# Two attention score passes in one round: the first pass of an image beside the second pass of the image before it

**Trace summary.** One profiled execution on the slowest core, in us unless ns is written; L12 is line 12 of the kernel. 1 busy time (PEld: TensorE's weight loads), 2 busy tenths in 40 slices (PEclk: granted clock), 3 DMA queues, 4 the chain that ended last, 5 costly groups with the idle time before them and its releaser, 6 DMA issues.

```text
span 1360.4 us, 26122 instructions
## 1 busy us (share of the span) xinstructions
PE 1025.7 (75%) x7883; PEld 741.6 (55%) x7884; DVE 695.9 (51%) x1719; ACT 466.4 (34%) x912; POOL 588.9 (43%) x673
## 2 busy tenths in 40 slices
PE   5586677688767778777776641499999999999950
PEld 4454434444444444444443321388888899988840
DVE  3962245655554565554555538434444444444427
ACT  2243243344444344444343320233333333333300
POOL 4155100544433544433444473345555555555420
PEclk8798677788787788787788765599999999999975
DMA  7000102112222211121221221022222222222129
GB/s 202 1 1 0 39 25 71 58 54 67 73 74 67 78 48 59 64 78 62 78 79 47 78 76 11 16 65 74 70 69 69 73 66 73 69 73 69 39 67 327
DMA packets 85311, 92.15 MB, mean 68 GB/s; under 512 B 18929, under 2 KB 77585, under 8 KB 85137
## 3 DMA queue, kind: packets, MB, share of 16 engines
q1 hardware_dynamic: 74560, 68.48, 15.8%
q0 software_dynamic: 8400, 22.32, 5.2%
q10 hardware_dynamic: 2304, 0.78, 0.3%
HBM read 51.70 MB, written 27.00 MB: 58 GB/s over the span
## 4 chain that ended last, share of the span: by engine, by line
PE 59%; DVE 13%; SPq 7%; issue 6%; ACT 5%; DMA 4%; POOL 3%; ACTq 1%; DVEq 0%; POOLq 0%
PE acc L1792 15%; PE big L1782 15%; SPq L436 5%; PE big L1609 5%; PE acc L1651 5%; PE py L1660 4%; PE acc L1586 3%; DMA work<-work 2%; PE px L1562 2%; DVE work L1170 2%; PE px L1570 2%; DVE work L1193 2%; ACT expert_w L873 1%; PE py L1676 1%; ACT work L848 1%
## 5 line engine op out<-in xcount | busy, mean ns | idle before, releaser
L1792 PE MATMUL acc<-expert_w,work 128*128 x1872 | 213.6, 275 | 4.9 <-DVE work L1377 4.9
L957 ACT ACTIVATE work<-big,work 128x256 f32<-128x256 f32 x312 | 122.1, 475 | 276.2 <-DVE work L1377 236.8
L1782 PE MATMUL big<-work,expert_w 128*128 128x256 f16 x1872 | 214.1, 275 | 2.9 <-ACT work L950 2.9
L1782 PEld LDWEIGHTS big<-work,expert_w 128*128 x1872 | 184.6, 99 | 26.3 <-issue 3.4
L1792 PEld LDWEIGHTS acc<-expert_w,work 128*128 128x128 f16 x1872 | 182.9, 99 | 26.9 <-issue 5.2
L1170 DVE TENSOR_REDUCE work<-big 128x4 f32<-128x1024 f32 x128 | 151.7, 1220 | 68.1 <-PE big L1609 67.8
L1609 PE MATMUL big<-work 50*128 50x256 f16 (+1 forms) x1024 | 113.1, 333 | 79.0 <-DVE work L1170 44.9
L1388 DVE SCALAR_TENSOR_TENSOR work<-acc,work 128x256 f32<-128x256 f32 x78 | 29.5, 419 | 193.0 <-PE acc L1792 193.0
L1609 PEld LDWEIGHTS big<-work 50*128 50x128 f16 (+1 forms) x1024 | 39.6, 106 | 161.1 <-DVE work L1170 66.0
L690 POOL DMA_INDIRECT y_rows<-work,sidx x78 | 99.6, 1277 | 47.5 <-POOL sidx L687 33.9
L1190 DVE STREAM_TRANSPOSE work<-acc 128x512 f32<-128x512 f32 x32 | 22.9, 717 | 156.6 <-PE acc L1651 156.6
(11 more groups left out here) (312 smaller groups left out, 1637.2 us busy)
## 6 DMA issues: line engine op xcount, KB each, us to landing
work<-in_L_ffn_W SPq DMA_DIRECT2D x32, 512.0 KB, 4.4
work<-expert_w SPq DMA_DIRECT2D x192, 64.0 KB, 2.6
work<-y_rows SPq DMA_DIRECT2D x32, 256.0 KB, 4.1
h_rows<-work SPq DMA_DIRECT2D x16, 256.0 KB, 2.2
x_rows<-expert_w SPq DMA_DIRECT2D x16, 256.0 KB, 2.3
m_rows<-work SPq DMA_DIRECT2D x16, 256.0 KB, 2.2
mats<-h_rows SPq DMA_DIRECT2D x32, 128.0 KB, 2.2
expert_w<-in_x SPq DMA_DIRECT2D x3, 1024.0 KB, 21.5
```

What stands on the lines that cost most here:

```text
L957: last = s.activation(hf[:, f, :], big[:, half, k * TT:(k + 1) * TT], ACT.Gelu_apprx_tanh, bias=b1e[:, bass.ds(e * FC + f, 1)], scale=1.0 ...
L1782: last = t_.matmul(dst, w[:, bass.ds(e * (NC * F) + (c * F + f * P), P)], x[:, c, :], start=(n == 0 and c == 0), stop=(n == 2 and c == NC ...
L1792: last = t_.matmul(acc[:, 2 * t, :], x[:, f, t * P:(t + 1) * P], w[:, bass.ds(e * (FC * D) + f * D, D)], start=(f == 0 and n == 0), stop=( ...
```

**Old kernel.**

| what | before |
|---|---|
| time, median of 3 runs (lowest to highest) | 1365.49 us (1364.27 to 1365.74) |
| the profiled execution: its time, its span | 1362.12 us, 1360.4 us |
| PE busy, share of the span | 1025.7 us, 75% |
| DVE busy | 695.9 us, 51% |
| ACT busy | 466.4 us, 34% |
| POOL busy | 588.9 us, 43% |
| chain that ended last | PE 59%, DVE 13%, SP queue 7%, issue 6%, ACT 5%, DMA 4% |

**Reference program.**

```python
h = _layernorm(x, ln1_g, ln1_b)
q = (h @ Wq).reshape(Bb, Ss, H, Dh)      # Ss = 256 tokens, H = 16 heads, Dh = 16
k = (h @ Wk).reshape(Bb, Ss, H, Dh)
v = (h @ Wv).reshape(Bb, Ss, H, Dh)
scores = jnp.einsum('bqhd,bkhd->bhqk', q, k) / jnp.sqrt(jnp.float32(Dh))
attn = jax.nn.softmax(scores, axis=-1)
ctx = jnp.einsum('bhqk,bkhd->bqhd', attn, v).reshape(Bb, Ss, Dd)
x = x + ctx @ Wo
```

**Change tried.** A round now holds the second pass of image i and the first pass of image i+1, step by step beside each other; `big[:, 0]` belongs to the first pass and `big[:, 1]` to the second. The maxima go back in two halves of four steps each. The stacks are interleaved in the partitions (every fourth row, 64 rows deep with zeros), come in three sets, and take 7 DMAs an image in place of 12. Expert weights are loaded in four pieces an image in place of two. All rounds are unrolled, and the first three stand between the last images of the DWT. Several small tiles moved (transposed maxima from `big` to `px`, the q projection from `acc` to `py`, temporaries into `expert_w`).

```diff
-        for i in range(-3, 4):
-            image_round(i, i % 2)
-        with eng.Fori(2, 6) as j:
-            image_round(2 * j, 0)
-            image_round(2 * j + 1, 1)
-        for i in range(12, B + 2):
-            image_round(i, i % 2)
+    FIRST_ROUND, LAST_ROUND = -5, B + 2
...
-    DWT_REST += [("out", n) for n in range(10, 16)]
+    DWT_REST += [("out", 10), ("out", 11), ("round", -5), ("out", 12), ("round", -4), ("out", 13), ("out", 14), ("round", -3), ("out", 15)]
+    LATER_ROUNDS = range(-2, LAST_ROUND + 1)
...
+        def stack(dst, b, src, landed):
+
+            sp.dma_start(dst[b::4].rearrange("p s q -> p (s q)"), src).then_inc(landed.sem, 16)
...
+        def maximum_rows(i, half):
+            negmT_ready.wait(sp, i, half + 1)
+            sp.dma_start(qst[i % 3][3::32].rearrange("p s q -> p (s q)")[:, half * 1024:(half + 1) * 1024], negmT).then_inc(neg_in.sem, 16)
...
+        def maximum(i, u):
+            s_written.wait(dve, i, u + 1)
+            v.tensor_reduce(mx[:, :, :, u].rearrange("p c r -> p r c"), big[:, 0, :].rearrange("p (r c k) -> p r c k", r=2, c=NS), AX.X, ALU.max,
+                            negate=True).then_inc(max_done.sem, 1)
...
+        def first_scores(i, s):
+            if s == 0:
+                k_in.wait(pe, i, 3)
+                q_in.wait(pe, i, 4)
+                max_done.prior(pe, i, 8)
+            else:
+                max_done.wait(pe, i, s)
+            s_written.sig(scores(big[:, 0, :], s, qst[i % 3], kst[i % 3]))
+
+        def second_scores(i, s):
+            if s % 4 == 0:
+                neg_in.wait(pe, i, s // 4 + 1)
+            if s == 0:
+                exp_done.prior(pe, i, 8)
+            else:
+                exp_done.wait(pe, i, s)
+            p_written.sig(scores(big[:, 1, :], s, kst[i % 3], qst[i % 3]))
...
+        def image_round(i):
+            n1, n2, n3, n4, c1, c2, c3 = i + 1, i + 2, i + 3, i + 4, i - 1, i - 2, i - 3
+            for s in range(8):
+                if is_image(i):
+                    second_scores(i, s)
+                if is_image(n1):
+                    first_scores(n1, s)
+                if s == 0:
+                    if is_image(i):
+                        maximum_rows(i, 1)
+                    if is_image(c3):
+                        router_logits(c3)
+                if s == 1:
+                    if is_image(c1):
+                        context(c1, 3)
+                    if is_image(n3):
+                        splat_sums(n3)
+                if s == 2:
+                    if is_image(i):
+                        values(i)
+                    if is_image(n3):
+                        splat_states(n3)
+                if s == 3:
+                    if is_image(i):
+                        context(i, 0)
+                    if is_image(c1):
+                        output_projection(c1, 0)
+                    if is_image(n2):
+                        attention_input(n2)
+                if s == 4:
+                    if is_image(c1):
+                        output_projection(c1, 1)
+                    if is_image(n2):
+                        project_k(n2)
+                    if is_image(n1):
+                        maximum_rows(n1, 0)
+                if s == 5:
+                    if is_image(n2):
+                        project_q(n2)
+                    if is_image(n4):
+                        front_turned(n4)
+                    if is_image(i):
+                        context(i, 1)
+                if s == 6:
+                    if is_image(n4):
+                        splat_products(n4)
+                if s == 7:
+                    if is_image(i):
+                        context(i, 2)
+                    if is_image(c2):
+                        router_tokens(c2)
+                    if is_image(n3):
+                        splat_output(n3)
```

More of the change, by code:

```diff
@@ L71, in wait, with prior @@
         self.await_(eng, (i + self.opened) * (self.per * self.unit) + n * self.unit, alone)
[L73 to L77, removed]
+    def prior(self, eng, i, n, back=1):
+        if i >= back:
+            eng.wait_ge(self.sem, (i - back) * (self.per * self.unit) + n * self.unit)
     def wait_before(self, eng, i, n, alone=None):
@@ L170, in build @@
     bandw = a1(B * 4).rearrange("p (i r) -> p i r", r=4)
-    assert used[0] <= 3 * E * NC * F // 2
+    LATE = 2 * NC * F // 2
+    assert used[0] <= 3 * E * NC * F // 2 - 2 * LATE // 2
+    late = [arena1[:, (n + 1) * E * NC * F // 2 - LATE:(n + 1) * E * NC * F // 2] for n in range(3)]
     rec_all = arena1[:, 3 * E * NC * F // 2:]
@@ L191, in build @@
     at_fixed = at[0]
[L192 to L200, removed]
+    t0, t0T, h2 = (v3(late[2][:, n * 512:(n + 1) * 512], 2) for n in range(3))
+    affT, zs = late[2][0:K, 1536:1792], late[2][0:K, 1792:2048]
+    qk_hi, qk_lo = late[0][:, 0:512].bitcast(F16), late[0][:, 512:1024].bitcast(F16)
+    hn = v3(late[1][:, 0:512], 2)
+    hhT = [v3(wk(512), 2) for _ in range(3)]
+    mT = v3(wk(512), 2)
+    h_t = mT
+    qst = [v3(wk(1024).bitcast(F16), 8) for _ in range(3)]
+    kst = [v3(wk(1024).bitcast(F16), 8) for _ in range(3)]
     vext = wk(1024).rearrange("p (c h e) -> p c h e", c=NS, h=H)
@@ new lines, in stacks @@
+        def stacks(i):
+            k, q = kst[i % 3], qst[i % 3]
+            p_written.prior(sp, i, 8, back=3)
+            neg_in.prior(sp, i, 2, back=3)
+            sp.dma_start(q[3::32].rearrange("p s q -> p (s q)"), k[7::32].rearrange("p s q -> p (s q)")).then_inc(q_in.sem, 16)
+            k_hi.wait(sp, i, 1)
+            stack(k, 0, qk_hi[:, 512:1024], k_in)
+            stack(k, 2, qk_hi[:, 512:1024], k_in)
+            k_lo.wait(sp, i, 1)
+            stack(k, 1, qk_lo[:, 512:1024], k_in)
+            q_hi.wait(sp, i, 1)
+            stack(q, 0, qk_hi[:, 0:512], q_in)
+            stack(q, 1, qk_hi[:, 0:512], q_in)
+            q_lo.wait(sp, i, 1)
+            stack(q, 2, qk_lo[:, 0:512], q_in)
@@ L479, in _ @@
+        for i in range(FIRST_ROUND, LAST_ROUND + 1):
+            image_round(i)
         for c in (*c_in, y_free, res_in):
@@ L631, in weights @@
         def weights(c, n, hi, lo):
[L633 to L639, removed]
+            raw = wraw[n % 2]
+            w_ld[n].wait(pool, c, 1)
@@ new lines, in weights @@
+            part_ = slice(c * 1024 + (n % 2) * 512, c * 1024 + (n % 2 + 1) * 512)
+            g.tensor_tensor(raw, raw, wscale[:].broadcast_to([P, 512]), ALU.mult).then_inc(w_hi.sem, 1)
+            w_hi.wait(pool, c, 2 * n + 1)
+            if (c, n) == (B - 2 * NC, 0):
+                h2_stored.wait(pool, B - 1, 1)
+                x3_ready.wait(pool, B - 1, 1)
+                q_in.wait(pool, B - 1, 4)
+                k_in.wait(pool, B - 1, 3)
+                outp_psum.wait(pool, B - 1, 1)
+                hnT_psum.wait(pool, B - 1, 1)
@@ L640, in weights, with image_round @@
+            if (c, n) == (B - NC, 0):
+                pv_done.wait(pool, B - 1, 4)
             g.tensor_copy(hi[:, part_], raw).then_inc(w_hi.sem, 1)
[L641 removed]
+            w_hi.wait(pool, c, 2 * n + 2)
             if n == 2:
[L643 to L644 removed]
+                x4_stored.wait(pool, c, 1)
+                m0_ready.wait(pool, c, 1)
             g.tensor_tensor(lo[:, part_], raw, hi[:, part_], ALU.subtract).then_inc(w_lo.sem, 1)
[L647 to L649 removed]
+        def image_round(i):
+            if is_image(i + 2):
+                back_scales(i + 2)
+            if is_image(i - 2):
@@ L661, in _ @@
+            if is_image(i + 5):
+                front_scales(i + 5)
         for n in range(B):
+            if n == B - NB:
+                image_round(-5)
             pool.wait_ge(bandw_ready, n // NB + 1)
@@ L665, in _ @@
             ins.then_inc(z_ready_w, 1)
-        run_rounds(pool, image_round)
+        for i in range(-4, LAST_ROUND + 1):
+            image_round(i)
         pool.wait_ge(img_done_pe, 1)
@@ L841, in attention_input @@
             rstd_b.wait(act, i, 2)
-            logit_psum.prior(act, i, 1, back=4)
+            hnT_psum.prior(act, i, 1)
             hn_ready.sig(normed(hn, h2, rstdb[:, 2:4], nbb[:, 2:4]))
@@ L846, in turned_input @@
             hnT_psum.wait(act, i, 1)
+            v_psum.prior(act, i, 1, back=3)
             for c in range(NC):
-                last = s.activation(hhT[:, c, :], px[:, c * 256:(c + 1) * 256], ACT.Identity,
+                last = s.activation(hhT[i % 3][:, c, :], px[:, c * 256:(c + 1) * 256], ACT.Identity,
                                     bias=b1[:, c:c + 1], scale=g1[:, c:c + 1])
@@ L927, in image_round @@
                 probabilities(i, 6)
+            if is_image(c1):
+                expert_tokens(c1)
+            if is_image(i):
                 probabilities(i, 7)
-            if c_:
-                expert_tokens(i - 1)
-        run_rounds(act, image_round)
+            if is_image(n4):
+                affinities(n4)
+        for kind, n in DWT_REST:
+            if kind == "in":
```

(185 more changed lines are left out.)

360 lines of the change are left out of this document (137 added, 223 removed).

**Outcome.** The kernel now needs 9.0% less time.

The changed kernel takes 1241.83 us (median of 4 runs, 1240.32 to 1242.97) where the kernel before takes 1365.32 us: a ratio of 0.9096, 95% interval 0.908 to 0.9112, or 123.5 us less. The forecast was 1260 us, with 1225 to 1315 as its range.

A forecast was written before the change was run, and what follows sets the result against it. The prediction took the order of work, with PE standing still, as the bound. Score stage 15 x 31.5 + 42 = 514.5 us, 100 less than 614.5, and scores 5 us earlier: 1365.5 - 105, about 1260 us; 8 in 10 within 1225 to 1315.

The forecast's parts named there:

- the order, not an engine: Score stage: no engine is full (PE works 29.7 of 40 us); eight reductions, then eight exponentials, with PE standing between.
- The return of the maxima: Score stage: PE stands still while maxima come back through a DMA; after the change they have half a round.
- The 12 stack DMAs ahead of them on the queue: DMA queue of the maxima: 12 stack DMAs ahead of them become 7 and lie behind them.
- PE's own work is then the limit: Score rounds after the change: PE's work sets the round, 29.7 us at clock 0.79, about 27 us at 0.87.
- The size of a round, 31.5 us: Score round after the change: about 27 us of PE work plus 4.5 us of remaining waits.
- as PE waits less, the clock should rise: PE's granted clock in the score stage: from 0.79 to about 0.87, hardly to the expert stage's 1.00.
- 23.5 us at full clock: PE's work in a score round: 29.7 us at clock 0.79 would be 23.5 us at full clock.
- The 4.5 us allowed for waits: Score round: 4.5 us of PE waits remain, from in-order work, one buffer a pass, and shared px and py.
- The 15 full rounds of 31.5 us: Score stage: of 17 rounds in place of 16, 15 are full and take 31.5 us each.
- The two ends of one pass each: Score stage: the first and last of 17 rounds hold one pass only, about 21 us each, 42 us together.
- Rounds inside the DWT should start the scores some 5 us earlier: Start of the score stage: rounds placed inside the DWT bring it forward by some 5 us.
- The way to the other side: Score steps: PE waits 1.5 us in each of eight, rounds of 42 us, about 1420 us; slower by over 0.2%: 0.10.

**Why the prediction was right, and in which steps it was not.**

The main cause: PE went through its work in a fixed order and stood still 10.2 of 40.2 us a round; with the second pass of one image beside the first pass of the next it stands still 3.1 of 31.4 us. That is 7.1 of the 8.8 us by which a round became shorter; the rest is PE's work, done 1.6 us faster. Over the 15 rounds from the first copy of the values (ScalarE makes one a round) to the last 139.0 us went (588.2 to 449.2 us), and the one round more of the longer pipeline takes 15.8 us back. That gives 123.2 us, beside 123.5 us measured (1365.32 to 1241.83 us).

- What bounds the kernel: the forecast said the order, not an engine. This held. Unrolling the old kernel without other changes took 1364.87 us beside 1363.87 us; the medians of the score matmul, the reduction and the exponential fell by at most 1.5%.
- The return of the maxima (split on VectorE, transposes, copy, DMA into the stacked queries) was said to be exposed before and hidden after. It held but for its transposes, for which PE still stands 1.5 us a round until the PSUM tile `px` is free, and it is the smaller part: with the return left out of the old kernel 35 us go (1329.21 us); with the return laid open again in the changed one some 48 us come back (1287.42 us). The other 76 us stay with the rest of the change: in that kernel PE waits for nothing but the return in the steady rounds, where the old one waited 3.1 us an image for reductions and 4.1 us for four short dependent pairs. These two were not told apart, and the interleaving was not run by itself.
- "The 12 stack DMAs ahead of them on the queue" were eight: four of the twelve went out behind the maxima's DMA already. The eight held that DMA back 1.0 us in the round traced; in the changed kernel it goes out 0.03 us after its copy. The step held in kind, and is about 1 us a round inside the return.
- That PE's own work is then the limit held: halving the contraction of the q, k and v projections took some 39 us off the changed kernel (the round 31.4 to 28.6 us), taking the maxima over half of the keys, which spares VectorE 4.2 us a round, only some 13 us (30.7 us).
- The size of a round, 31.5 us, was met (31.4 us), but by luck: two errors cancel. The step that failed is "as PE waits less, the clock should rise", to about 0.87 and 27 us of work: the clock was 0.82, 0.80 before, and the work 28.4 us. The forecast's own working, 23.5 us at full clock, gives 28.6 us at 0.82, so the clock is the whole of that error. The 4.5 us allowed for waits were 3.1 us, about half of them for an exponential and half for `px`.
- The 15 full rounds of 31.5 us were sized too long: from the first round's copy of the values to the last one's they average 29.9 us, since pieces of other images are missing at either end. That is 23 us of the sum. The two ends of one pass each, taken as 42 us, measured 491.3 - 449.2 = 42.1 us.
- "Rounds inside the DWT should start the scores some 5 us earlier" failed: scores start at 170.5 us, 170.6 us before. With all rounds put behind the DWT the kernel takes 1239.79 us, the same. What these rounds save behind the DWT they cost inside it: its last image is done at 153 us in place of 129 us.
- Together: 23 us more gained, 5 us less at the start and 1 us less behind the scores give 17 of the 18 us between the forecast 1260 us and the measured 1242 us.
- The way to the other side, 1.5 us of waiting in each of eight steps for the single buffer of a pass, which would have made 1420 us, did not come about: PE waits 1.8 us a round for exponentials and reductions together.

**What to carry to other kernels.**

Where two phases of one round load different engines and a slow return lies between them, put one phase of an item beside the other phase of the next, step by step; what is then hidden can be more than the longest wait, as the short dependent pairs get a step of distance as well (here PE stood 10.2 us a round before and 3.1 us after, and 3.0 us of the 10.2 were the return of the maxima). Count PE's waits by releaser and in a whole round: removing one alone can pay less than its length, as the next dependent pair moves up (with the return left out of the old kernel 3.0 us of waits an image went, but the score stretch became only 38.8 us shorter over 16 images, 2.4 us each, and PE waited 0.7 us in a place where it had not). Putting the pipeline's first rounds into the stage before brought nothing here (1241.83 us with it, 1239.79 us without), as that stage then ended 24 us later.

**What the runs showed of the hardware that was not expected.**

PE busy for 90% of the time (288.67 of 320 us) had a mean granted clock of only 0.82. One round of the changed kernel in stretches of 4 us (time, busy PE, PEld, DVE, ACT, POOL, clock, DMA share, GB/s):

```profile
405.00:409.00 4.00, 2.83 (x30) 1.59 (x28) 3.90 (x7) 2.30 (x5) 0.96 (x1) 1.00 0.58 199
409.00:413.00 4.00, 2.17 (x16) 1.55 (x13) 3.76 (x19) 1.46 (x3) 1.39 (x5) 0.73 0.00 0
413.00:417.00 4.00, 4.00 (x30) 2.02 (x31) 3.90 (x7) 2.27 (x5) 3.78 (x5) 0.50 0.22 74
417.00:421.00 4.00, 4.00 (x19) 2.79 (x20) 3.90 (x6) 2.29 (x5) 3.78 (x5) 0.50 0.20 66
421.00:425.00 4.00, 4.00 (x35) 2.10 (x34) 1.54 (x2) 1.99 (x4) 3.31 (x4) 0.99 0.20 66
```

The waits of the round lie together where one round passes into the next (start, duration, and in brackets PE's idle time just before):

```profile
408.84 0.74 PE L1662 MATMUL big<-work 64*128 64x256 f16 x8 [1.17 <-ACT expert_w L880]
411.41 0.37 PE L1696 MATMUL px<-ident,work 128*16 128x128 f16 x2 [1.83 <-DVE expert_w L1182]
```

After them the granted clock stands at the lower of its two levels, 1.2 GHz, to about 421 us although PE is busy without a break, and then at the upper, 2.4 GHz. The trace shows the same at all ten such places between 280 and 580 us: the clock falls at the waits and nowhere else, for some 10 us at six of them and some 14 us at four, worked out from slices of 4 us. So 3 us of waits in one place cost, besides themselves, some 9 us or more of work at half the clock; as an estimate from the rows shown, 4 to 5 us of a 31 us round. This is why the mean clock stayed at 0.82 with PE idle for a tenth of the time.

VectorE became slower beside GpSimd: it works 175.96/320 x 40.2 = 22.1 us a round before, 24.6 us after, with the same arithmetic but for the split of the maxima, which now comes in two halves (0.3 us more). The timeline of the changed kernel shows one case (start, duration):

```profile
404.70 0.19 DVE L1165 TENSOR_TENSOR work<-work 128x32 f32<-128x32 f32 x1
404.79 1.17 POOL L650 TENSOR_TENSOR expert_w<-work,expert_w 128x512 bf16<-128x512 f32 x1
404.93 1.07 DVE L1166 SCALAR_TENSOR_TENSOR work<-work,csq_b 128x32 f32<-128x32 f32 x1
```

The operation of 128x32 elements takes 1.07 us, median of all 16 images 1.06 us (0.19 us before): it ends at 406.00 us, and the one on GpSimd, begun 0.14 us earlier, at 405.96 us. The product of the affinities, with both inputs in SBUF as well, grew from 0.19 to 0.99 us, and in this round it ends at 415.38 us beside one on GpSimd that ends at 415.34 us. These two are 1.7 of the 2.5 us; the rest was not followed. The Trainium skill, SBUF — State Buffer, section "Who interferes with whom", states that a DVE instruction with two SBUF inputs contends with a GpSimd instruction that reads SBUF, that the pair of ports they share is locked by one of them at a time, and that the order of issue decides which one waits; the trace agrees, 1.07 us in place of 0.19 us. Here this lies in the piece of the chain that runs on VectorE at the round's end, just ahead of the waits that drop the clock.
